# A two-layer decoder with routed experts: expert results summed in DRAM by the scatters, read back as three rows per token

**Profile.** How to read it: one execution, slowest core, us unless ns; L and a number is a source line. 1 busy time by engine, 2 the same in 40 slices (tenths; PEclk the granted TensorE clock), 3 DMA queues, 4 the chain that set the end, 5 groups by cost and what they waited for, 6 DMA issues and landing times.

```text
span 1106.4 us, 23382 instructions
## 1 busy us (share of the span) xinstructions
PE 937.0 (85%) x6378; PEld 686.4 (62%) x6378; DVE 651.5 (59%) x3258; ACT 494.2 (45%) x1612; POOL 529.6 (48%) x529
## 2 busy tenths in 40 slices
PE   5788888779989989958899998863888899999993
PEld 3466666645557778636666666532677678887661
DVE  3367666753224445566877778663455456666765
ACT  1477667664112333415655555430344445555331
POOL 1000455777602445479905457771345455556332
PEclk9599889999999999967978788795999999999555
DMA  9965632118006997455341122495747665545775
GB/s 321 345 231 187 210 117 74 61 58 271 13 15 215 346 326 238 168 225 200 116 115 74 74 74 111 150 303 185 247 152 204 195 192 157 159 136 171 246 260 192
DMA packets 160592, 197.25 MB, mean 178 GB/s; under 512 B 28888, under 2 KB 144429, under 8 KB 158418
## 3 DMA queue, kind: packets, MB, share of 16 engines
q1 hardware_dynamic: 94706, 111.91, 32.6%
q0 software_dynamic: 22272, 48.08, 11.8%
q10 hardware_dynamic: 43488, 35.78, 10.2%
HBM read 112.44 MB, written 98.98 MB: 191 GB/s over the span
## 4 chain that ended last, share of the span: by engine, by line
PE 51%; ACT 12%; DMA 11%; DVE 10%; issue 7%; SPq 4%; ACTq 3%; POOL 2%; POOLq 0%; DVEq 0%
PE PS L274 19%; PE PS L610 9%; DMA yb<-YT,DI 7%; PE PS L626 6%; ACT R L947 4%; PE PS L437 4%; PE PS L415 3%; PE PS L399 3%; PE PS L278 2%; DVE MX L1199 2%; PE PS L279 2%; PE PS L619 2%; ACT R L955 1%; SPq L734 1%; DMA yba<-YT,DI 1%
## 5 line engine op out<-in xcount | busy, mean ns | idle before, releaser
L807 POOL DMA_INDIRECT buf<-R,RI x240 | 234.6, 977 | 262.4 <-DVE RI L1333 114.0
L843 POOL DMA_INDIRECT yb<-YT,DI x192 | 186.7, 973 | 233.8 <-DVE DI L1356 117.5
L610 PE MATMUL PS<-R,XT 128*128 x640 | 164.9, 386 | 1.6 <-DVE XT L1363 1.6
L1042 ACT ACTIVATE YT<-PS,WC 128x256 f32<-128x256 f32 x224 | 106.2, 474 | 122.7 <-DMA yb<-YT,DI 74.5
L274 PE MATMUL PS<-R 128*128 128x256 f32 (+2 forms) x352 | 120.9, 485 | 39.3 <-DVE R L1215 9.2
L1363 DVE COPY XT<-PS 128x256 f32<-128x256 f32 x224 | 94.7, 423 | 65.0 <-PE PS L279 64.2
L610 PEld LDWEIGHTS PS<-R,XT 128*128 128x128 f32 x640 | 115.8, 213 | 10.0 <-issue 2.7
L274 PEld LDWEIGHTS PS<-R 128*128 128x128 f32 (+1 forms) x352 | 72.5, 223 | 71.7 <-issue 31.7
L626 PE MATMUL PS<-R,AT 128*128 (+1 forms) x320 | 111.9, 435 | 0.1
L1094 ACT ACTIVATE SL<-PS 128x128 f32<-128x128 f32 (+1 forms) x160 | 42.6, 266 | 147.7 <-PE PS L610 127.2
L947 ACT ACTIVATE R<-R,MX 128x120 f32<-128x120 f32 x256 | 80.0, 389 | 46.6 <-DVE MX L1199 46.1
(11 more groups left out here) (194 smaller groups left out, 1804.7 us busy)
## 6 DMA issues: line engine op xcount, KB each, us to landing
BX<-buf SPq DMA_DIRECT2D x224, 140.0 KB
R<-in_egu SPq DMA_DIRECT2D x64, 256.0 KB, 4.2
yb<-Z ACTq DMA_DIRECT2D x16, 1024.0 KB
R<-yb SPq DMA_DIRECT2D x16, 1024.0 KB, 4.8
R<-yb SPq DMA_DIRECT2D x16, 768.0 KB, 5.1
buf<-Z ACTq DMA_DIRECT2D x8, 1120.0 KB, 11.2
R<-in_ed SPq DMA_DIRECT2D x64, 128.0 KB, 4.7
buf<-Z SPq DMA_DIRECT2D x40, 140.0 KB
```

Source lines behind the costliest of these rows:

```text
L610: x = e.matmul(PS[:, 2 + j % 2, 0:2 * wd], XT[:, j % 3, k, :], src[:, bass.ds(regs[j], 1), k * 2 * wd:(k + 1) * 2 * wd].rearrange("p a n - ...
L807: e.indirect_dma_start(out=(buf1 if l else buf0)[:, :], out_offset=bass.IndirectOffsetOnAxis(ap=RI[:, n % 6, k:k + 1].bitcast(U32), axis=0 ...
L843: e.indirect_dma_start(out=yb[:, :], out_offset=bass.IndirectOffsetOnAxis(ap=DI[:, j:j + 1].bitcast(U32), axis=0), in_=YT[:, i % 3, :], in ...
L1042: e.activation(YT[:, i % 3, :], PS[:, 4 + j % 2, 0:256], ACT.Copy, scale=WC[:, j % 8:j % 8 + 1]).then_inc(S["a_yt"], 1)
```

**Starting point.**

| | us |
|---|---|
| median of 3 runs | 1114.68 |
| lowest, highest | 1109.95, 1117.04 |
| profiled execution, its own time | 1108.4 |
| its span | 1106.4 |

**Computes.**

```
x = x + xattn0(layernorm(x), ctx, mask)
x = x + ffn0(layernorm(x))     # 64 experts, 8 per token, at most 128 tokens per expert, plus a shared expert
x = x + xattn1(layernorm(x), ctx)
x = x + ffn1(layernorm(x))     # 32 experts, 6 per token, no limit; 16 anchor experts, 1 per token; a shared expert
```

**Patch.** The two buffers with a row per token and choice, yb0 and yb1, are replaced by three sums per layer, ys0_0 to ys0_2 and ys1_0 to ys1_2, with one row of 256 floats per token. The scatter of tile i adds its rows to the sum i % 3 in DRAM instead of writing them; the destination is the token's number. Before it is issued, POOL also waits for the scatter three back, which adds to the same sum. The anchors' scatters write as before. ACT clears six sums of 2 MB (12 stores) in place of yb0's 16 MB (16 stores). SP reads two tiles of tokens by three transfers, one per sum, in place of one transfer per tile of eight rows, and in layer 1 one tile by three transfers in place of one of six rows. DVE adds the pair of tiles 0 and 1, POOL the other seven pairs, each with three instructions of 512 columns.

```diff
 def constants():
...
-    t = np.arange(NT, dtype=np.float32)[None, :, None] * P + p[:, :, None]
-    k = np.arange(8, dtype=np.float32)[None, None, :]
+    t = np.arange(NT, dtype=np.float32)[None, :, None] * P + p[:, :, None] + np.zeros((1, 1, 8), np.float32)
...
-        ("d0", (t * K0 + k - OFF).reshape(P, -1)),
-        ("d1", (np.where(k < 6, t * 6 + k, t) - OFF).reshape(P, -1)),
+        ("row", (t - OFF).reshape(P, -1)),
...
-    yb0 = nc.dram_tensor("yb0", [2048 * K0, D], F32)
-    yb1 = nc.dram_tensor("yb1", [2048 * 6, D], F32)
+    ys0 = [nc.dram_tensor(f"ys0_{i}", [2048, D], F32) for i in range(3)]
+    ys1 = [nc.dram_tensor(f"ys1_{i}", [2048, D], F32) for i in range(3)]
...
-        YL = [YLA[:, 0:2048], YLA[:, 2048:4096], AW0R]
+        YL = [a_.rearrange("p (s n d) -> p s n d", s=3, n=2) for a_ in (YLA[:, 0:1536], YLA[:, 2048:3584], AW0R[:, 0:1536])]
...
-        YF = R[:, 0:NT * 1536].rearrange("p (s n) -> p s n", s=NT)
+        YF = R[:, 0:NT * 768].rearrange("p (n s d) -> p n s d", n=NT, s=3)
...
-        yv0 = yb0.rearrange("(t k) d -> t (k d)", k=K0)
-        yv1 = yb1.rearrange("(t k) d -> t (k d)", k=6)
+        yv0 = [y.rearrange("(n p) d -> p n d", p=P) for y in ys0]
+        yv1 = [y.rearrange("(n p) d -> p n d", p=P) for y in ys1]
...
+            elif n < 2:
+                w.wait_ge("d_xc", 1)
             else:
-                w.wait_ge("p_xc", 1 if n == 1 else n - 1)
+                w.wait_ge("p_xc", n // 2)
...
-                for n in range(3):
-                    e.dma_start(YL[n % 3], yv0[n * P:n * P + P, :]).then_inc(S[f"yl{n % 3}"], 16)
-                for n in range(NT):
-                    if n + 3 < NT:
-                        waits_x(w, 1, n)
-                        e.dma_start(YL[n % 3], yv0[(n + 3) * P:(n + 4) * P, :]).then_inc(S[f"yl{n % 3}"], 16)
+                for g in range(NB):
+                    if g > 2:
+                        waits_x(w, 1, 2 * (g - 3))
+                    for i in range(3):
+                        e.dma_start(YL[g % 3][:, i, :, :], yv0[i][:, 2 * g:2 * g + 2, :]).then_inc(S[f"yl{g % 3}"], 16)
                 waits_x(w, 1, 0)
-                waits_x(w, 1, 2)
                 waits_x(w, 1, NT - 1)
                 w.wait_ge("s_v", 16)
...
-                e.dma_start(YF[:, n, :], yv1[n * P:n * P + P, :]).then_inc(S[f"yf{n % 4}"], 16)
+                for i in range(3):
+                    e.dma_start(YF[:, n, i, :], yv1[i][:, n, :]).then_inc(S[f"yf{n % 4}"], 16)
...
-            def put_back(i, yb, bound):
+            def put_back(i, yb, add):
                 w.wait_ge("a_yt", i + 1)
                 w.wait_ge("d_di", i + 1)
                 j = i if i < E0 else i - E0
+                if i > 2:
+                    w.wait_ge(f"yt{i % 3}", 16 * (i // 3))
                 e.indirect_dma_start(
                     out=yb[:, :], out_offset=bass.IndirectOffsetOnAxis(ap=DI[:, j:j + 1].bitcast(U32), axis=0),
-                    in_=YT[:, i % 3, :], in_offset=None, bounds_check=bound, oob_is_err=False).then_inc(S[f"yt{i % 3}"], 16)
-
-            w.wait_ge("z_y0", 16 * 16)
+                    in_=YT[:, i % 3, :], in_offset=None, bounds_check=2047, oob_is_err=False,
+                    compute_op=ALU.add if add else ALU.bypass).then_inc(S[f"yt{i % 3}"], 16)
+
+            w.wait_ge("z_y0", 16 * 12)
             for i in range(E0):
-                put_back(i, yb0, 2048 * K0 - 1)
+                put_back(i, ys0[i % 3], True)
 
             def y_add():
-                for n in range(NT):
-                    if n not in (0, 2):
-                        yl = YL[n % 3]
-                        w.wait_ge(f"yl{n % 3}", 16 * (n // 3 + 1))
-                        e.tensor_tensor(yl[:, 0:1024], yl[:, 0:1024], yl[:, 1024:2048], ALU.add).then_inc(*py.up())
-                        for wd in (512, 256):
-                            w.wait_ge("p_y", py.n)
-                            e.tensor_tensor(yl[:, 0:wd], yl[:, 0:wd], yl[:, wd:2 * wd], ALU.add).then_inc(*py.up())
-                        w.wait_ge("p_y", py.n)
-                        w.wait_ge("d_add", 16)
-                        e.tensor_tensor(X[:, n, :], X[:, n, :], yl[:, 0:256], ALU.add).then_inc(S["p_xc"], 1)
+                for g in range(1, NB):
+                    yl, x = YL[g % 3], X[:, 2 * g:2 * g + 2, :]
+                    w.wait_ge(f"yl{g % 3}", 48 * (g // 3 + 1))
+                    w.wait_ge("d_add", 16)
+                    e.tensor_tensor(yl[:, 0], yl[:, 0], yl[:, 1], ALU.add).then_inc(*py.up())
+                    e.tensor_tensor(x, x, yl[:, 2], ALU.add).then_inc(*py.up())
+                    w.wait_ge("p_y", py.n)
+                    e.tensor_tensor(x, x, yl[:, 0], ALU.add).then_inc(S["p_xc"], 1)
                     yield from pause(7)
 
             py = Chain(S["p_y"])
 
             sweep(1, main, nothing, finish_of(1), y_add(), [])
             for i in range(NTL):
-                yb, bound = (yb1, 2048 * 6 - 1) if i < T1 else (yba, 2047)
-                put_back(E0 + i, yb, bound)
+                put_back(E0 + i, ys1[(E0 + i) % 3] if i < T1 else yba, i < T1)
...
-            y0f = yb0.rearrange("a b -> (a b)").rearrange("(p r n) -> p r n", p=P, n=D)
-            places = [(b0f, r) for r in range(0, 64, 8)] + [(y0f, r) for r in range(0, 128, 8)]
+            yfs = [y.rearrange("a b -> (a b)").rearrange("(p r n) -> p r n", p=P, n=D) for y in ys0 + ys1]
+            places = [(b0f, r) for r in range(0, 64, 8)] + [(yf, r) for yf in yfs for r in (0, 8)]
...
-            w.wait_ge("z_y0", 16 * 16)
+            w.wait_ge("z_y0", 16 * 12)
...
             def y_add():
+                yl, x = YL[0], X[:, 0:2, :]
+                w.wait_ge("yl0", 48)
+                w.wait_ge("d_add", 16)
+                e.tensor_tensor(yl[:, 0], yl[:, 0], yl[:, 1], ALU.add).then_inc(*dv.up())
+                e.tensor_tensor(x, x, yl[:, 2], ALU.add).then_inc(*dv.up())
+                w.wait_ge("dv", dv.n)
+                e.tensor_tensor(x, x, yl[:, 0], ALU.add).then_inc(S["d_xc"], 1)
                 for n in range(NT):
-                    if n in (0, 2):
-                        yl = YL[n % 3]
-                        w.wait_ge(f"yl{n % 3}", 16 * (n // 3 + 1))
-                        e.tensor_tensor(yl[:, 0:1024], yl[:, 0:1024], yl[:, 1024:2048], ALU.add).then_inc(*dv.up())
-                        for wd in (512, 256):
-                            w.wait_ge("dv", dv.n)
-                            e.tensor_tensor(yl[:, 0:wd], yl[:, 0:wd], yl[:, wd:2 * wd], ALU.add).then_inc(*dv.up())
-                        w.wait_ge("dv", dv.n)
-                        w.wait_ge("d_add", 16)
-                        e.tensor_tensor(X[:, n, :], X[:, n, :], yl[:, 0:256], ALU.add).then_inc(S["d_xc"], 1)
                     xc.add(n)
-                    yield from pause(7)
+                    if n % 2:
...
             def yf_add(n):
-                yl = YF[:, n, :]
-                w.wait_ge(f"yf{n % 4}", 16 * (n // 4 + 1))
-                e.tensor_tensor(yl[:, 0:768], yl[:, 0:768], yl[:, 768:1536], ALU.add).then_inc(*dv.up())
-                t = dv.n
-                w.wait_ge("dv", t)
+                yl = YF[:, n]
+                w.wait_ge(f"yf{n % 4}", 48 * (n // 4 + 1))
                 w.wait_ge("d_add", 32)
-                e.tensor_tensor(X[:, n, :], X[:, n, :], yl[:, 512:768], ALU.add).then_inc(*dv.up())
-                e.tensor_tensor(yl[:, 0:256], yl[:, 0:256], yl[:, 256:512], ALU.add).then_inc(*dv.up())
+                e.tensor_tensor(X[:, n, :], X[:, n, :], yl[:, 2, :], ALU.add).then_inc(*dv.up())
+                e.tensor_tensor(yl[:, 0, :], yl[:, 0, :], yl[:, 1, :], ALU.add).then_inc(*dv.up())
                 w.wait_ge("dv", dv.n)
-                e.tensor_tensor(X[:, n, :], X[:, n, :], yl[:, 0:256], ALU.add).then_inc(S["d_xf"], 1)
+                e.tensor_tensor(X[:, n, :], X[:, n, :], yl[:, 0, :], ALU.add).then_inc(S["d_xf"], 1)
```

More of the change, by code:

```diff
@@ L979, in finish @@
                     scattered(w, l, n - 6)
-                    e.copy(hr[:, 264:272], cst("d1" if l else "d0")[:, 8 * n:8 * n + 8]).then_inc(S["a_d"], 1)
+                    e.copy(hr[:, 264:272], cst("row")[:, 8 * n:8 * n + 8]).then_inc(S["a_d"], 1)
                     if l == 0:
@@ L1391, in y_add @@
             def y_add():
-                for n in range(NT):
-                    if n in (0, 2):
-                        yl = YL[n % 3]
-                        w.wait_ge(f"yl{n % 3}", 16 * (n // 3 + 1))
-                        e.tensor_tensor(yl[:, 0:1024], yl[:, 0:1024], yl[:, 1024:2048], ALU.add).then_inc(*dv.up())
-                        for wd in (512, 256):
-                            w.wait_ge("dv", dv.n)
-                            e.tensor_tensor(yl[:, 0:wd], yl[:, 0:wd], yl[:, wd:2 * wd], ALU.add).then_inc(*dv.up())
-                        w.wait_ge("dv", dv.n)
-                        w.wait_ge("d_add", 16)
```

(7 more changed lines are left out.)

2 lines of the change are left out of this document (removed).

**Outcome.** Slower: a run takes 4.9% more time than it did.

The changed kernel takes 1167.02 us (median of 10 runs, 1160.89 to 1170.27) against 1112.75 (10 runs, 1106.79 to 1117.04) beside it: ratio 1.0486, interval 1.0456 to 1.0516. The forecast of 1141 had the sign and was 26 us short; 1167 lies in the range, and in forecast A's own (1125 to 1170).

The account below looks back on a forecast made before the run. Mostly PE was taken as the bound, with scatter landings already waited for. Terms +14 + 4 + 18 - 10 = +26 on the profiled 1108.4 give 1134; the median lies 6.3 higher, so 1141 us, range 1086 to 1200.

Parts of the forecast that it names:

- forecast A: The main forecast, whole kernel: slower, 1141 us, own range 1125 to 1170, chance 32%.
- What bounds the kernel: Chain of waits: mostly PE, with landings of expert scatters 7% of the span, so the change loads something already waited for.
- Step 1: Experts 0 while weights stream, 341 to 432 us: engines full, scatters' 15.4% share paid once more, +14 us (0 to 28).
- Step 2: Experts 0 after the weights, 432 to 462 us: ring of three at 1.61 against 1.43 per tile, +4 us (0 to 16).
- Step 3: Experts 1: landing grows 1.2 to 4.2 us, over the 3.64 the ring allows; 94 tiles at 0.19, +18 us (0 to 60).
- the bound from above: Landing's largest growth: a DRAM load in series, 2.12 us, plus 0.97 of POOL's time for twice the descriptors, 3.1 us.
- Step 4: POOL's extra wait on the scatter three back: always already met, since ACT waited for the same semaphore, 0 us.
- Step 5: Start of attention 1: POOL's fewer additions save 12.8 us, some 3 taken up by DVE and PE, -10 us (5 to 16).
- conflict of POOL and DVE: Later in attention 1: a smaller conflict of the two engines, claimed hidden by PE; no size given.
- Step 6: Clearing: four stores of 1 MB fewer, in attention 0 on ACT's queue; nobody waits for them, 0 us.
- Step 7: Anchors: read-back halves and the DMA jam should go, but likeliest the clock falls as before, 0; if it stays, -20 us.
- The rule weighed in the prediction: Reducing transfer at half a copy's rate: step 1's +14, landing only 0.32 us longer, nearly nothing from steps 2 and 3.

Follow-up runs that it names:

- e5_pool: Kernel before, plain writes, plus a 512-column memset on POOL ahead of each expert scatter: 1129.2 us, ratio 1.0186 to the kernel before.
- e7_late4: Changed kernel with layer 1's read-back begun four anchor tiles later: 1142.3 us, ratio 1.0328 to the kernel before.
- e3_add_l1: Changed kernel with scatters adding in layer 1 only, layer 0's writing (result not the reference's): 1132.5 us, ratio 1.0225 to the kernel before.
- e3_add_l0: Changed kernel with scatters adding in layer 0 only, layer 1's writing (result not the reference's): 1117.7 us, ratio 1.0077 to the kernel before.
- e1_write: Changed kernel with every scatter writing instead of adding (result not the reference's): 1082.6 us, ratio 0.9793 to the kernel before.
- e6_ring6_before: Kernel before with six YT buffers and semaphores in place of three: 1083.2 us, ratio 0.9834 to the kernel before.

**Why the prediction was right in sign and short in size.**

- **What bounds the kernel**: held. The scatters were in the chain already, and the chain's share of them is what grew.
- **Step 1, experts 0 with full engines (+14)**: in line with the trace, the term mis-sized. The share of the scatters rose from 15.4 to 32.7%, where I had 25 to 30, and an adding scatter takes 0.82 us of the engines, not 2 x 0.32 = 0.64. By 441 us ten scatters fewer had been issued (40 against 50), and at 1.92 each that is 19 us. How much of it is the engines and how much POOL's longer instruction was not split; POOL's part is not nothing, since e5_pool lost 6 us in this stage.
- **Step 2, the quiet end of experts 0 (+4)**: the landing of 3.57 was right (3.7), the bound was not. The ring gives (0.47 + 0.78 + 3.7) / 3 = 1.65; the last 20 intervals take 38.48 us, 1.92 each, which is POOL's 1.84 and a little waiting. Against 1.43 before, some 7 us for the last 14 tiles.
- **Step 3, experts 1 (+18; measured +38)**: the step that failed. "POOL's 0.97 us I leave as it is" was the error, though the bound from above had 0.97 more in it: POOL's instruction grew to 1.547. 0.97 + 0.30 had left POOL 0.36 us of slack at PE's 1.63; 1.55 + 0.30 leaves none and is 0.22 over. With a ring of six the adding costs 19 us, and 128 tiles at 0.22 would be 28 where nothing else was late. The other half is the ring, the one thing that this step had priced, and its +18 was close: from depth three to six the changed kernel gains 20 us (283.8 to 263.8; 13 to 15 from e7_late4's and e3_add_l1's experts 1), the kernel before 0.4. Of it 13.7 come with the buffers alone (270.1), and the wait on the sum behind them is worth 6.3.
- **Step 4, POOL's extra wait (0)**: nearly. Where ACT had waited for the same landing it cost nothing; POOL shows 21 such waits, 16.4 us in all, most of them beside POOL's own backlog, and the 6.3 us above are about what they cost in experts 1.
- **Step 5, start of attention 1 (-10)**: about right as a sum, -6.8 to the first maximum and -3.4 until the tables are done. Two things were missed. POOL's first addition starts 12.0 us after the last scatter (488.33 to 500.29), 9.8 before: I had not charged the longer last landing here. And from there to the maximum it is 21.5 us instead of 30.5, though POOL has added tiles 2 to 5 by 508.68: DVE, not POOL, now comes last in the chain, with its own pair of tiles (L1391 to L1394, 504.71 to 509.24), and with the normalization of a tile pair that takes 0.74 us while POOL rests and 2.57 while POOL adds:

```profile
511.01 0.74 DVE L1173 TENSOR_SCALAR R<-X,MV,NW 128x256 f32<-128x256 f32 x2 [0.51 <-ACT NW L908]
...
516.07 2.57 DVE L1173 TENSOR_SCALAR R<-X,MV,NW 128x256 f32<-128x256 f32 x2 [3.17 <-ACT NW L908]
```

  The "conflict of POOL and DVE" that I put later in the attention and called hidden stands on the path here. Over both traces the instruction of L1173 (L1177 before) takes 0.41 us in the 51 cases in which POOL does not add; beside a POOL that adds it takes 0.91 on average in 9 cases before and 1.34 in 4 after.
- **Step 6, clearing (0)**: held, +0.6 to the first scatter.
- **Step 7, the anchors (0, or -20 if the clock stays)**: the forecast 0 held, with a wait that I did not name: SP stands for the landing of the last adding scatter just before the clock falls. Without that stand e7_late4 has the -20 (-22), but e3_add_l0 has no such stand either and its clock falls, so the cause of the fall is not shown.

The rule weighed in the prediction, the Trainium skill's "Collectives: The Full Stack", section "The bandwidth ceiling: the fold count and why AG ≠ RS ≠ AR", says of a ReduceScatter that its add needs two source reads on one ring and that it so goes at half the rate of the copy. The direction agrees with the trace, the size does not. By that rule my estimate would be 0.64 us of engine time and 0.32 more of landing; the rows show 0.82 and 1.3.

What the packets show is 96 more of them per adding scatter: from 48 (22272 in all, with 46 to 48 per scatter in the stages) to 144. All packets of the core by size, in experts 1 before and then after:

```profile
DMA packets 43222, 41.92 MB, mean 173 GB/s; under 512 B 14370, under 2 KB 40107, under 8 KB 43183
```

```profile
DMA packets 52859, 39.92 MB, mean 148 GB/s; under 512 B 17154, under 2 KB 52822, under 8 KB 52822
```

Before, 3076 packets lie between 2 and 8 KB, after, none. They are the scatters': from the first to the last scatter of experts 1 the traces have 3062 packets of 4096 bytes before, 162 ns each on average, and 12288 of 1024 bytes after, 133 ns each; in experts 0 it is 1947 at 161 ns and 7793 at 117 ns. So four plain rows share a packet, 40 ns a row, and an adding row has its own, at 117 to 133 ns.

The Trainium skill, "DMA: Bandwidth & Descriptors", section "SWDGE vs HWDGE vs iDMA", puts a packet at preferably no more than 4096 bytes. Its section "The descriptor swizzle" gives every engine eight data descriptors and one for the completion, on the write side of a 1 MiB transfer. By both I estimate two packets for the eight rows of an engine and one for the completion, times 16: 48, and the plain scatter agrees. One packet per row and one would be 9 x 16 = 144, as the adding scatter has it. That each row then waits for its own read, about 0.1 us (0.82 / 8), is my reading of these counts; no run here separates it from the longer transfer itself.

What stays open: why the clock falls in the kernel before and not in it with six buffers. The stretches of PE look alike (8.33 busy of 10 us from 1021 to 1031 before, 8.36 from 1009 to 1019 with six buffers), so PE's gaps in one stretch don't tell it. Nor do they in e1_write and e3_add_l0: 8.37 and 8.28 us busy of the 10 us ahead of the lines shown above. And the 22 us that adding costs in experts 0 at depth six is engine time or POOL's in a mix that was not split: up to 441 us the DMA share is over 1.0 and POOL is not dense, behind it POOL is.

**What to carry to other kernels.**

Before you put arithmetic into a transfer, price three things from rows: the instruction that issues it, the engines' time per row, and the landing. Here the instruction became the bound of experts 1, and the landing cost another 13 to 20 us there through the ring; the engines' time grew most where they were full already, and its own part was not split off. An engine with 0.36 us of slack per tile is a bound as soon as its instruction grows by 0.57. And where ACT or PE waits for landings in a ring of three, try a deeper ring first: it gave 9 us in experts 0 here with no change in what is computed, and with the clock of the tail, which came with it for a reason not shown, 1.7%.

**What the runs showed that I had not expected.**

- An adding indirect scatter of 128 rows of 1 KB keeps POOL for 1.54 us, a plain one 0.97; the DMA engines for 0.82 us in place of 0.32; it lands in 3.7 in place of 2.4 in a quiet stretch, and takes 144 packets in place of 48, with one row in each where a plain one has four.
- The reads that an adding transfer makes are missing from the page's HBM figure, which fell by 16.9 MB; what grew is the DMA engines' time per scatter, from 0.32 and 0.26 us to 0.82.
- ACT's waits in 36 of 44 tiles under full DMA engines were not free, as I had taken them to be for e6_ring6_before: six buffers gave 9 us in that stage. From 349 to 441 us the engines moved 326 GB/s with six buffers and 307 with three, at nearly the same share, 0.96 and 0.94; why they leave room for that is open.
